# Per-node numbers spread over the partitions in groups of 512 columns, with the diagonals on GpSimd

## The chip, the cores and the metric

The kernel runs on one core of a Trainium2 chip. A core has five engines that run side by side: TensorE (PE in the profile, with its weight loads as PEld), VectorE (DVE), ScalarE (ACT), GpSimd (POOL) and SyncE (SP). They meet only through semaphores. Data lies in SBUF, 128 partitions wide; TensorE writes its results to PSUM, which has eight banks of 512 float columns in each partition. The metric is the device time of one execution in microseconds (us); less is better.

## What is computed

Four layers of a graph network over 6250 nodes with 128 features and 200000 edges. Each layer adds to x what it makes of the rectified layer norm of x:

```python
edge_index = jnp.stack([src, dst])
h = jnp.maximum(_layernorm(x, axis=-1), 0.0)
x = x + _L0_gnn_ref(h, edge_index, ...)   # GIN: sum over edges, two products, batch norm
h = jnp.maximum(_layernorm(x, axis=-1), 0.0)
x = x + _L1_gnn_ref(h, edge_index, ...)   # attention over edges
h = jnp.maximum(_layernorm(x, axis=-1), 0.0)
x = x + _L2_gnn_ref(h, edge_index, ...)   # three SAGE steps, mean over edges
h = jnp.maximum(_layernorm(x, axis=-1), 0.0)
x = x + _L3_gnn_ref(h, edge_index, ...)   # edge network and node network
```

Two places matter here. In the attention layer

```python
e = jax.nn.leaky_relu(a_src[src] + a_dst[dst], NEG_SLOPE)
e_max = jax.ops.segment_max(e, dst, num_segments=N)
e_exp = jnp.exp(e - e_max[dst])
```

every weight of an edge has the maximum of its target node subtracted. In the SAGE layer

```python
mean = agg / jnp.maximum(cnt, 1.0)[:, None]
```

every sum is divided by the number of edges that end at the node.

## The kernel before

The 6250 nodes are padded to 49 tiles of 128. Two layouts occur: node by partition (node p of tile t in partition p, a number per node being a column of a 128x49 array), and node by column (6272 columns, one for each node, the same in every partition or with features over partitions). An earlier stage has built the adjacency, counts of edges between pairs of nodes, so the attention layer and the SAGE layer are dense work over 6272 target columns.

Both need a number per node as a row that stands in every partition: the attention layer the largest score of each target (`s["mean"]`, from line 1665), the SAGE layer the inverse count (`s["start"]`, line 1769). `on_every_partition` (lines 1177 to 1189) makes such a row. For seven tiles at a time VectorE multiplies the identity by the column of numbers, which gives seven diagonals of 128x128 side by side (line 1180); TensorE multiplies them by a matrix of ones from the left, seven products of 128 columns (line 1185), so that every partition of the result holds the sum over partitions, that is the one number on the diagonal; VectorE copies the 896 columns out of PSUM (line 1188). Seven rounds make 6272 columns. There is one buffer for the diagonals and one for the result, and `relay` (above line 120) lets each step wait for the one before it on a single semaphore.

In the attention layer the row is written to `h` and then used twice (lines 1667 and 1668): `wide` becomes the row of target terms `wide2` minus it, and `wide2` becomes 0.2 times itself minus it. The stage behind (lines 1693 to 1755) goes through adjacency, target columns and source tiles with ScalarE, VectorE and TensorE, all of which wait at its start for the end of the block before: every `nc.Block()` ends with all engines meeting.

At the end of the attention layer VectorE scales `h`, adds a bias and adds the rectified result to x (line 1761), each an operation over 6272 columns. Then `layer_norm_in_halves` begins with `moments_of_nodes`: 49 statistics of 128 columns, in a loop of seven rounds of seven (line 1057), their aggregation (line 1064), a square root on ScalarE, and a stage by groups of four tiles on VectorE, ScalarE and TensorE. After it come line 1769 and the second use of `on_every_partition`, into `wide2`, and then a chain of small products that prepares weights (line 1773 and on) and the SAGE layer itself.

The order of work in each block is written out by hand, for each engine as its own program. No planner and no queue decides it.

## Time and profile before

| | |
|---|---|
| median of 3 runs | 7929.53 us (7927.18 to 7931.61) |
| the profiled execution | 7936.03 us, its span 7934.3 us |
| TensorE busy | 5757.7 us (73%) |
| VectorE busy | 5795.9 us (73%) |
| ScalarE busy | 2885.3 us (36%) |
| GpSimd busy | 2816.0 us (35%) |
| mean granted TensorE clock | 0.829 of full speed |

The page gives each engine's busy time as a share of the span, then the span in 40 equal slices with the busy share of each in tenths, then the costliest groups of instructions. The kernel is a sequence of stages with different limits, so the shares over the whole span say little about one stage; the timeline of a stage shows what waits for what. A row of the timeline is: start in us, duration in us, engine, line, operation, output<-inputs, shape, count, and in brackets how long the engine had been idle before and what ended that.

### The profile page before, as it was taken

How to read it: one execution, taken by the hardware profiler on the slowest of the kernel's cores; microseconds unless marked ns; L12 is line 12 of the kernel's file. 1: busy time of each engine (PE TensorE's matmuls, PEld its weight loads, DVE VectorE, ACT ScalarE, POOL GpSimd, SP SyncE). 2: the span in 40 equal slices, each digit the busy share in tenths (PEclk: the TensorE clock that was granted, in tenths of full speed). 3: DMA queues.
4: the chain of work that ended last, by engine and by line, in shares of the span. 5: the costliest groups of instructions: out<-in, count | busy, mean ns of one | idle time of the engine just before them, and what ended most of it. 6: DMA issues, size and time to landing. Idle time of an engine off the chain costs nothing. (4 is left out here: it accounts for less than half of the span.)

```text
span 7934.3 us, 125951 instructions
## 1 busy us (share of the span) xinstructions
PE 5757.7 (73%) x34171; PEld 3893.1 (49%) x34171; DVE 5795.9 (73%) x14393; ACT 2885.3 (36%) x6377; POOL 2816.0 (35%) x2821
## 2 busy tenths in 40 slices
PE   4777777787756676677730388858999977777779
PEld 4455555555532222222220277754445566666669
DVE  6888888888869898776669899982112267777779
ACT  0222222222237788445420188850000023333322
POOL 0577777777751260000000000000000066666655
PEclk9666666656569999899965699979999999999989
DMA  3233333333347666499949566636777777777777
GB/s 111 86 103 103 103 103 103 103 103 103 103 93 174 170 179 179 141 359 416 350 193 422 230 215 214 213 104 231 240 256 251 237 188 196 200 200 197 200 152 230
DMA packets 1025358, 1498.35 MB, mean 189 GB/s; under 512 B 110297, under 2 KB 701678, under 8 KB 1011260
## 3 DMA queue, kind: packets, MB, share of 16 engines
q1 hardware_dynamic: 764484, 1183.12, 45.9%
q0 software_dynamic: 85536, 167.71, 8.1%
q10 hardware_dynamic: 174682, 139.54, 6.3%
q8 instruction: 319, 5.23, 0.3%
q14 instruction: 337, 2.76, 0.1%
HBM read 1070.80 MB, written 419.13 MB: 188 GB/s over the span
## 5 line engine op out<-in xcount | busy, mean ns | idle before, releaser
L798 POOL DMA_INDIRECT bucketed<-arena,wide x1563 | 1544.5, 988 | 728.6 <-issue 712.8
L2258 PE MATMUL psum<-wide,arena 128*128 x4160 | 807.8, 335 | 308.7 <-DVE arena L2309 303.7
L2171 POOL DMA_INDIRECT arena<-table,src_i x832 | 816.6, 982 | 461.0 <-PE psum L2272 284.4
L2258 PEld LDWEIGHTS psum<-wide,arena 128*128 128x128 f32 x4160 | 655.9, 206 | 449.8 <-issue 386.4
L993 PE MATMUL psum<-arena 128*128 128x512 bf16 x2304 | 654.4, 413 | 290.7 <-DVE arena L938 218.0
L2099 POOL DMA_DIRECT2D table<-wide x13 | 9.6, 737 | 2405.5 <-DVE wide L1998 2405.5
L686 PE MATMUL psum<-w_edge,arena 128*128 128x256 f32 x1568 | 855.9, 645 | 0.0
L2309 DVE TENSOR_SCALAR arena<-wide,tile_first 128x128 f32 x2080 | 535.4, 305 | 305.2 <-ACT psum L2210 154.3
L1749 PE MATMUL psum<-sums,arena 128*128 128x129 f32 x4802 | 602.6, 281 | 156.5 <-DVE arena L1739 156.5
L691 PE MATMUL psum<-arena 128*128 128x49 bf16 x1568 | 353.5, 225 | 456.6 <-ACT wide L715 389.7
L938 DVE TENSOR_SCALAR arena<-sums 128x512 bf16<-128x512 int16 x2304 | 671.7, 367 | 0.0
L715 ACT CAST wide<-psum 49x49 f16<-49x49 f32 x1568 | 312.5, 199 | 971.9 <-PE psum L693 807.8
L1749 PEld LDWEIGHTS psum<-sums,arena 128*128 128x128 f32 x4802 | 556.3, 192 | 202.9 <-DVE arena L1739 202.9
L993 PEld LDWEIGHTS psum<-arena 128*128 128x128 bf16 x2304 | 235.0, 102 | 704.0 <-issue 527.0
L693 PE MATMUL psum<-arena 128*113 128x177 bf16 x1568 | 555.0, 354 | 0.0
L1937 PE MATMUL psum<-arena,h 128*128 128x512 f16 (+1 forms) x2548 | 542.2, 369 | 10.6 <-DMA arena<-halved 10.6
L2217 ACT ACTIVATE arena<-psum 128x128 f32<-128x128 f32 x832 | 229.8, 276 | 784.6 <-PE psum L2258 659.0
L1701 ACT ACTIVATE arena<-wide,s_a_mild 128x1280 f32<-128x1280 f32 (+1 forms) x245 | 326.7, 1334 | 439.7 <-PEq L115 439.7
L691 PEld LDWEIGHTS psum<-arena 128*128 128x128 bf16 x1568 | 169.5, 108 | 629.8 <-ACT wide L715 625.7
L1018 ACT COPY wide<-psum 128x512 f32<-128x512 f32 x637 | 370.3, 581 | 274.4 <-PE psum L993 236.6
L623 PE MATMUL psum<-blank 128*128 128x120 bf16 x1728 | 421.2, 260 | 18.7 <-PEq L115 18.7
L743 DVE SCALAR_TENSOR_TENSOR arena<-arena,wide,before_b 128x128 bf16<-128x128 bf16 x1568 | 427.7, 347 | 0.0
(499 smaller groups left out, 12213.0 us busy)
## 6 DMA issues: line engine op xcount, KB each, us to landing
arena<-halved SPq DMA_DIRECT2D x441, 384.0 KB, 3.8
arena<-adjacency SPq DMA_DIRECT2D x98, 1568.0 KB, 7.8
adjacency<-wide SPq DMA_DIRECT2D x588, 256.0 KB
arena<-adjacency SPq DMA_DIRECT2D x196, 640.0 KB, 3.9
arena<-adjacency SPq DMA_DIRECT2D x111, 768.0 KB, 7.9
halved<-arena SPq DMA_DIRECT2D x147, 384.0 KB, 7.8
wide<-bucketed ACTq DMA_DIRECT2D x208, 256.0 KB
arena<-bucketed SPq DMA_DIRECT2D x416, 128.0 KB
```

The costliest lines, as they stand in the source:

```text
L686: e.matmul(terms(k, c), lhsT=attr[k][:, at:at + P], rhs=W["edge"][:, :, :].rearrange("p c n -> p (c n)"), start=True, stop=True)
L691: e.matmul(psum[:, 0, 192:192 + TILES], lhsT=hot[k][:, c, by_low], rhs=hot[k][:, c, by_src], start=False, stop=True, skip_group_check=True)
L693: update = e.matmul(psum[0:SPAN, 0, 0:TILES + P], lhsT=hot[k][:, c, by_dst], rhs=hot[k][:, c, by_both], start=False, stop=True, skip_group ...
L743: e.scalar_tensor_tensor(same[k][:, c, :], drow[k][:, c * P:(c + 1) * P], tiles_in[:, ds(n * BODY + c, 1), 0], before_b[:, :], ALU.is_equa ...
L798: e.indirect_dma_start(bucketed, bass.IndirectOffsetOnAxis(ap=places[k][0:size, c:c + 1], axis=0), rows[k][0:size, c, :], None).then_inc(s ...
L938: e.tensor_scalar(hot_key[:, k % AHEAD, :], from_one[:, 0:GROUP * P], key_of[:, k:k + 1], None, op0=ALU.is_equal).then_inc(s_ready, 1)
L993: e.matmul(flat[:, ds((bucket[k] & (BANKS - 1)) * 512, 512)], lhsT=hot_src[at // BATCHED % batches_ahead][:, at % BATCHED // 2, :, at % 2] ...
L1749: last = e.matmul(psum[:, 4 * (r % 2) + c // 3, 129 * (c % 3):129 * (c % 3) + 129], lhsT=slots[n % 4][:, c * P:(c + 1) * P], rhs=node_rhs( ...
L1937: last = e.matmul(psum[:, 4 * (p % 2) + j, 0:width], lhsT=nodes[:, q, w, :], rhs=pieces[m % RING][:, 512 * j:512 * j + width], start=q == ...
L2171: e.indirect_dma_start(ring[:, k, c, :], None, table, bass.IndirectOffsetOnAxis(ap=src_i[:, chunk:chunk + 1], axis=0)).then_inc(s_got[k], 16)
L2258: e.matmul(flat[:, ds((chunk & 3) * 512 + 2048, P)], lhsT=hot[:, i % 8, :], rhs=table_in[:, ds(tile * P, P)], start=False, stop=True, skip ...
L2309: e.tensor_scalar(hot[:, i % 8, :], rows[:, ds((chunk[k] & 15) * P, P)], tile_first[:, ds(tile[k], 1)], None, op0=ALU.is_equal).then_inc(l ...
```

## The change

`on_every_partition` and its buffers go. What it did is written out at its two places, in groups of 512 columns (12 groups and one of 128): GpSimd makes the diagonals of four tiles in one of two buffers of 512 columns; TensorE makes one product of 512 columns into one of four banks of PSUM (banks 4 to 7); the taker reads PSUM. In the attention layer the taker is VectorE, whose two operations (subtraction, and scaled subtraction) read the group's columns from PSUM and no longer from `h`, so the copy out of PSUM goes, and the two operations over 6272 columns become thirteen pairs. For the inverse counts the taker is ScalarE, which copies to `wide2`; this work moves from behind the layer norm to the block in front of it, in which VectorE adds to x and makes the 49 statistics without a loop. GpSimd also scales the inverse counts there. `layer_norm_in_halves(measured=True)` then leaves the statistics out and begins with their aggregation. Six semaphores of the adjacency stage are used again (`build_free`).

```diff
--- before.py
+++ after.py
@@ -1020,9 +1020,11 @@
                         e.copy(psum[:, k, :], blank[:, :]).then_inc(s_clear, 1)
 
             return (Baton(s_turn, CHUNK_BLOCKS), Baton(s_turned, CHUNK_BLOCKS), Baton(s_found, BLOCKS),
-                    [Baton(s_stored[k], stored[k]) for k in range(BANKS)])
-
-        build_turn, build_turned, build_found, build_stored = build_adjacency()
+                    [Baton(s_stored[k], stored[k]) for k in range(BANKS)],
+                    [Baton(s_pick, BLOCKS), Baton(s_rows, BLOCKS), Baton(s_staged, BUCKETS), Baton(s_cols, 4),
+                     Baton(s_one, 2), Baton(s_ready, HITS), Baton(s_used, HITS + AHEAD)])
+
+        build_turn, build_turned, build_found, build_stored, build_free = build_adjacency()
 
 
         def tiles(n=TILES):
@@ -1050,14 +1052,15 @@
         def by_tiles(view, n):
             return view.rearrange("p (t f) -> p t f", t=n // P)
 
-        def moments_of_nodes():
+        def moments_of_nodes(measured=False):
 
             def stats(e, i):
                 for k in range(BATCH):
                     last = e.bn_stats(moments[:, ds(i * BATCH + k, 1), :].rearrange("p a s -> p (a s)"),
                                       x[:, ds(i * BATCH + k, 1), :].rearrange("p a f -> p (a f)"))
                 return last
-            run([("vector", stats, 1)], BATCHES)
+            if not measured:
+                run([("vector", stats, 1)], BATCHES)
 
             def aggregate(e, _):
                 for k in range(TILES):
@@ -1071,8 +1074,8 @@
 
         norm_high, norm_low = free_signals.pop(), free_signals.pop()
 
-        def layer_norm_in_halves():
-            moments_of_nodes()
+        def layer_norm_in_halves(measured=False):
+            moments_of_nodes(measured)
             run([("vector", lambda e, _: e.tensor_scalar(s["rstd"][:, :], s["rstd"][:, :], NODE_UNIT, None, op0=ALU.mult), 1)])
             done, rectified, flipped, by_feature = (moves[n] for n in ("vector", "scalar", "flipped", "by_feature"))
             normal = [part(arena, 512 * k, 512) for k in range(3)]
@@ -1171,22 +1174,6 @@
 
         s_stored = Baton(sem("s_stored"))
         table_nodes = table.rearrange("(i p) f -> p i f", p=P)
-        stage_at = 4608
-        stage = [part(arena, stage_at + 896 * k, 896).rearrange("p (t n) -> p t n", t=BATCH) for k in range(2)]
-
-        def on_every_partition(column, dest):
-
-            def diagonals(e, i):
-                return e.tensor_tensor(stage[0][:, :, :], ident[:, :].unsqueeze(1).broadcast_to(tiles(BATCH)),
-                                       column[:, ds(i * BATCH, BATCH)].unsqueeze(2).broadcast_to(tiles(BATCH)), ALU.mult)
-
-            def spread(e, i):
-                for c in range(BATCH):
-                    last = e.matmul(batch_psum(0)[:, c, :], lhsT=ones[:, :], rhs=stage[0][:, c, :], start=True, stop=True)
-                return last
-            run([("vector", diagonals, 1), ("tensor", spread, 1),
-                 ("vector", lambda e, i: e.tensor_copy(batch(dest, i), batch_psum(0)), 1)], BATCHES)
-
 
         slabs = [part(arena, SLAB * k, SLAB) for k in range(3)]
 
@@ -1663,10 +1650,33 @@
             run([("vector", top_wait, 1),
                  ("vector", lambda e, _: e.tensor_tensor(s["top"][:, :], s["top"][:, :], s["a_dst"][:, :], ALU.add), 1),
                  ("vector", lambda e, _: e.scalar_tensor_tensor(s["mean"][:, :], s["top"][:, :], SLOPE, s["top"][:, :], ALU.mult, ALU.max), 1)])
-            on_every_partition(s["mean"], h)
-            run([("vector", lambda e, _: e.tensor_tensor(part(wide, 0, NODES), part(wide2, 0, NODES), part(h, 0, NODES), ALU.subtract), 1),
-                 ("vector", lambda e, _: e.scalar_tensor_tensor(part(wide2, 0, NODES), part(wide2, 0, NODES), SLOPE, part(h, 0, NODES),
-                                                                ALU.mult, ALU.subtract), 1)])
+            diagonal = [part(arena, 512 * k, 512) for k in range(2)]
+            top_diag, top_row, top_taken = build_free.pop(), build_free.pop(), build_free.pop()
+            with nc.Block() as block:
+                @block.gpsimd
+                def _(e):
+                    for g, (a, n) in enumerate(dst_groups):
+                        if g >= 2:
+                            e.wait_ge(top_row.sem, top_row.at + g - 1)
+                        t, k = a // P, n // P
+                        e.tensor_tensor(diagonal[g % 2][:, 0:n].rearrange("p (t n) -> p t n", t=k), ident[:, :].unsqueeze(1).broadcast_to([P, k, P]),
+                                        s["mean"][:, t:t + k].unsqueeze(2).broadcast_to([P, k, P]), ALU.mult).then_inc(top_diag.sem, 1)
+
+                @block.tensor
+                def _(e):
+                    for g, (a, n) in enumerate(dst_groups):
+                        e.wait_ge(top_diag.sem, top_diag.at + g + 1)
+                        if g >= 4:
+                            e.wait_ge(top_taken.sem, top_taken.at + g - 3)
+                        e.matmul(psum[:, 4 + g % 4, 0:n], lhsT=ones[:, :], rhs=diagonal[g % 2][:, 0:n], start=True, stop=True).then_inc(top_row.sem, 1)
+
+                @block.vector
+                def _(e):
+                    for g, (a, n) in enumerate(dst_groups):
+                        e.wait_ge(top_row.sem, top_row.at + g + 1)
+                        e.tensor_tensor(part(wide, a, n), part(wide2, a, n), psum[:, 4 + g % 4, 0:n], ALU.subtract)
+                        e.scalar_tensor_tensor(part(wide2, a, n), part(wide2, a, n), SLOPE, psum[:, 4 + g % 4, 0:n],
+                                               ALU.mult, ALU.subtract).then_inc(top_taken.sem, 1)
 
             per = 10
             turns = [(per * r, min(per, TILES - per * r)) for r in range(-(-TILES // per))]
@@ -1758,16 +1768,50 @@
                  ("vector", lambda e, _: e.reciprocal(s["rden"][:, :], s["rden"][:, :]), 1),
                  ("vector", lambda e, _: e.tensor_tensor(h[:, :, :], h[:, :, :], s["rden"][:, :].unsqueeze(2).broadcast_to(tiles()), ALU.mult), 1),
                  ("vector", lambda e, _: e.tensor_tensor(h[:, :, :], h[:, :, :], row["L1_gnn_bias"][:, :].unsqueeze(1).broadcast_to(tiles()), ALU.add), 1),
-                 ("vector", lambda e, _: e.scalar_tensor_tensor(part(x, 0, NODES), part(h, 0, NODES), 0.0, part(x, 0, NODES), ALU.max, ALU.add), 1)])
+                 ])
+            mean_diag, mean_row, mean_taken = build_free.pop(), build_free.pop(), build_free.pop()
+            with nc.Block() as block:
+                @block.vector
+                def _(e):
+                    e.scalar_tensor_tensor(part(x, 0, NODES), part(h, 0, NODES), 0.0, part(x, 0, NODES), ALU.max, ALU.add).then_inc(relay_baton.sem, 1)
+                    e.wait_ge(relay_baton.sem, relay_baton.at + 1)
+                    for t in range(TILES):
+                        last = e.bn_stats(moments[:, t, :], x[:, t, :])
+                    last.then_inc(relay_baton.sem, 1)
+                    e.wait_ge(relay_baton.sem, relay_baton.at + 2)
+
+                @block.gpsimd
+                def _(e):
+                    e.tensor_scalar(s["start"][:, :], s["rcount"][:, :], 1.0 / COUNT_UNIT, None, op0=ALU.mult).then_inc(mean_diag.sem, 1)
+                    e.wait_ge(mean_diag.sem, mean_diag.at + 1)
+                    for g, (a, n) in enumerate(dst_groups):
+                        if g >= 2:
+                            e.wait_ge(mean_row.sem, mean_row.at + g - 1)
+                        t, k = a // P, n // P
+                        e.tensor_tensor(diagonal[g % 2][:, 0:n].rearrange("p (t n) -> p t n", t=k), ident[:, :].unsqueeze(1).broadcast_to([P, k, P]),
+                                        s["start"][:, t:t + k].unsqueeze(2).broadcast_to([P, k, P]), ALU.mult).then_inc(mean_diag.sem, 1)
+
+                @block.tensor
+                def _(e):
+                    for g, (a, n) in enumerate(dst_groups):
+                        e.wait_ge(mean_diag.sem, mean_diag.at + g + 2)
+                        if g >= 4:
+                            e.wait_ge(mean_taken.sem, mean_taken.at + g - 3)
+                        e.matmul(psum[:, 4 + g % 4, 0:n], lhsT=ones[:, :], rhs=diagonal[g % 2][:, 0:n], start=True, stop=True).then_inc(mean_row.sem, 1)
+
+                @block.scalar
+                def _(e):
+                    for g, (a, n) in enumerate(dst_groups):
+                        e.wait_ge(mean_row.sem, mean_row.at + g + 1)
+                        e.copy(part(wide2, a, n), psum[:, 4 + g % 4, 0:n]).then_inc(mean_taken.sem, 1)
+            relay_baton.at += 2
             return ([Baton(signal, 16 * len(range(k, len(work), 4))) for k, signal in enumerate(s_slot)]
                     + [Baton(signal, 16 * len(range(k, 2 * TILES, 3))) for k, signal in enumerate(s_piece)])
 
         attention_signals = attention()
 
 
-        layer_norm_in_halves()
-        run([("vector", lambda e, _: e.tensor_scalar(s["start"][:, :], s["rcount"][:, :], 1.0 / COUNT_UNIT, None, op0=ALU.mult), 1)])
-        on_every_partition(s["start"], wide2)
+        layer_norm_in_halves(measured=True)
 
         w_agg = W["L3_gnn_W1b"]
         run([("tensor", lambda e, _: e.transpose(psum[:, 0, 0:P], W["L3_gnn_W1b"][:, :], ident[:, :]), 1),
```

VectorE before, from the last small step of the scores to the next stage. `s_mean` holds the largest scores, `arena` the diagonals, `h` the row. The rows from L111 to the COMPARE_AND_BRANCH are one loop of seven rounds.

```order
L1665 SCALAR_TENSOR_TENSOR s_mean<-s_top 128x49 [waits relay]
L115 UNCONDITIONAL_BRANCH
L120 UNCONDITIONAL_BRANCH [waits barrier_Pool_Activation_PE_DVE_SP_release]
L1180 ISA [waits relay]
L1180 TENSOR_TENSOR arena<-ident,s_mean 128x896
L1188 ISA [waits relay]
L1188 COPY h<-psum 128x896
L111 COMPARE_AND_BRANCH
L1667 TENSOR_TENSOR wide<-wide,h 128x6272 [waits relay]
L1668 SCALAR_TENSOR_TENSOR wide<-wide,h 128x6272 [waits relay]
```

And VectorE now at the same place. `s_ready` is the semaphore that TensorE raises after each group's product; the two middle rows stand twelve times.

```order
L1652 SCALAR_TENSOR_TENSOR s_mean<-s_top 128x49 [waits relay]
L115 UNCONDITIONAL_BRANCH
L1673 UNCONDITIONAL_BRANCH [waits barrier_Pool_Activation_PE_DVE_SP_release]
L1677 TENSOR_TENSOR wide<-wide,psum 128x512 [waits s_ready]
L1678 SCALAR_TENSOR_TENSOR wide<-wide,psum 128x512
L1677 TENSOR_TENSOR wide<-wide,psum 128x128 [waits s_ready]
L1678 SCALAR_TENSOR_TENSOR wide<-wide,psum 128x128
```

The diagonals and the copies are gone from VectorE, and the two operations wait group by group for TensorE.

GpSimd now, from the transfers of the first layer (L1396) to those of the last but one (L2143); before, nothing stood between the two. `s_cols` and `s_staged` are the semaphores that GpSimd and TensorE raise in the second place.

```order
L1396 DMA heavy_rows<-arena 128x128 [waits gin_heavy]
L1662 TENSOR_TENSOR arena<-ident,s_mean 128x512 x2
L1662 TENSOR_TENSOR arena<-ident,s_mean 128x512 [waits s_ready] x10
L1662 TENSOR_TENSOR arena<-ident,s_mean 128x128 [waits s_ready]
L1785 TENSOR_SCALAR s_start<-s_rcount 128x49
L1791 TENSOR_TENSOR arena<-ident,s_start 128x512 [waits s_cols]
L1791 TENSOR_TENSOR arena<-ident,s_start 128x512
L1791 TENSOR_TENSOR arena<-ident,s_start 128x512 [waits s_staged] x10
L1791 TENSOR_TENSOR arena<-ident,s_start 128x128 [waits s_staged]
L2143 DMA table<-wide 128x4x128 [waits sage3_row] x12
```

From the third group on, a diagonal waits for the product of the group two before it.

VectorE now, at the end of the attention layer.

```order
L1770 TENSOR_TENSOR h<-h,r_L_gnn_bias 128x6272 [waits relay]
L115 UNCONDITIONAL_BRANCH
L1774 UNCONDITIONAL_BRANCH [waits barrier_Pool_Activation_PE_DVE_SP_release]
L1776 SCALAR_TENSOR_TENSOR x<-h,x 128x6272
L1779 BN_STATS moments<-x 128x6 [waits relay]
L1779 BN_STATS moments<-x 128x6 x48
L1773 UNCONDITIONAL_BRANCH [waits relay]
L120 UNCONDITIONAL_BRANCH [waits barrier_Pool_Activation_PE_DVE_SP_release]
L1067 BN_AGGR mean_var<-moments 128x2 [waits relay]
```

The operation on x, which stood in the same block as the bias, now opens the block of the statistics; GpSimd's rows with `s_start` lie in that block too.

## Rows read from the trace of the kernel before

**Rows 1.** The page's slices: GpSimd's busy tenths in 40 slices of the span.

```profile
POOL 0577777777751260000000000000000066666655
```

**Rows 2.** Groups by shape, VectorE, 3900 to 5500: count | busy us, mean ns | idle.

```profile
L1057 DVE BATCH_NORM_STATS2 moments<-x x98 | 23.5, 294 | 6.5 <-DVE moments L1057 5.1 <-PEq L115 0.7 <-PEq L1505 0.7
...
L1527 DVE TENSOR_TENSOR x<-x,psum 128x512 f32<-128x512 f32 x12 | 8.2, 688 | 3.8 <-PE psum L1520 3.8
```

**Rows 3.** Timeline, 4445 to 4545: start, duration, engine, line, operation.

```profile
4463.23 0.21 DVE L1665 SCALAR_TENSOR_TENSOR s_mean<-s_top 128x49 f32<-128x49 f32 x1
4464.06 1.09 DVE L1180 TENSOR_TENSOR arena<-ident,s_mean 128x896 f32<-128x896 f32 x1 [0.61 <-PEq L115]
...
4465.20 3.36 PE L1185 MATMUL psum<-arena,ones 128*128 128x128 f32 x14 [4.87 <-DVE arena L1180]
4468.70 1.09 DVE L1188 COPY h<-psum 128x896 f32 x1 [3.56 <-PE psum L1185]
...
4502.65 1.09 DVE L1188 COPY h<-psum 128x896 f32 x1 [3.55 <-PE psum L1185]
4504.06 6.69 DVE L1667 TENSOR_TENSOR wide<-wide,h 128x6272 f32<-128x6272 f32 x1 [0.32 <-PEq L115]
...
4517.78 2.62 ACT L1701 ACTIVATE arena<-wide,s_a_mild 128x1280 f32<-128x1280 f32 x2 [439.71 <-PEq L115]
```

**Rows 4.** Timeline, 5250 to 5480.

```profile
5277.62 6.69 DVE L1761 SCALAR_TENSOR_TENSOR x<-h,x 128x6272 f32<-128x6272 f32 x1
5285.04 1.69 DVE L1057 BATCH_NORM_STATS2 moments<-x  x7 [0.72 <-PEq L115]
...
5299.10 3.33 DVE L1064 BATCH_NORM_AGGREGATE mean_var<-moments 128x2 f32<-128x6 f32 x49 [0.64 <-DVEq L115]
...
5326.52 0.29 DVE L1086 TENSOR_TENSOR h<-arena,h 128x128 f16<-128x128 f32 x1 [0.30 <-ACT h L1115]
...
5367.48 0.44 PE L1773 MATMUL psum<-ident,w_L_gnn_W1b 128*128 128x128 f32 x1 [1.56 <-PEq L115]
```

**Rows 5.** Groups by shape, GpSimd, whole span.

```profile
L2354 POOL TENSOR_TENSOR wide<-wide,arena 128x128 f32 x208 | 142.0, 683 | 52.1 <-POOL wide L2354 48.1 <-ACT arena L2362 4.0
...
L2173 POOL TENSOR_TENSOR x<-x,r_L_gnn_b2b 128x6272 f32<-128x6272 f32 x1 | 13.4, 13389 | 0.0
...
L893 POOL TENSOR_TENSOR src_i<-h 128x416 f32<-128x416 f32 x4 | 3.8, 952 | 0.0
```

**Rows 6.** Timeline, float products of 512 columns, two stages before.

```profile
3967.70 3.75 PE L1455 MATMUL psum<-sums,w_L_gnn_W 128*128 128x512 f32 x4 [3.23 <-PEq L1308]
...
4059.23 10.69 PE L1561 MATMUL psum<-wide,arena 128*128 128x512 f32 x26
```

**Rows 7.** Windows: length, busy us (count) of PE, PEld, DVE, ACT, POOL, clock, DMA.

```profile
3968.00:3972.00 4.00, 4.00 (x5) 1.46 (x5) 0.00 (x0) 1.20 (x2) 0.00 (x0) 0.50 0.00 0
3972.00:3976.00 4.00, 4.00 (x10) 1.85 (x9) 1.38 (x2) 2.79 (x5) 0.00 (x0) 0.95 0.00 0
...
4060.00:4064.00 4.00, 4.00 (x11) 1.76 (x10) 0.00 (x0) 2.79 (x7) 0.00 (x0) 1.00 0.00 0
...
4463.00:4470.00 7.00, 3.36 (x14) 3.06 (x14) 2.66 (x5) 0.00 (x0) 0.00 (x0) 0.56 0.00 1
```

**Rows 8.** Timeline, GpSimd beside VectorE, 7655 to 7673 and 7780 to 7790.

```profile
7655.49 0.92 DVE L2309 TENSOR_SCALAR arena<-wide,tile_first 128x128 f32 x3 [1.21 <-PE psum L2258]
...
7656.71 14.39 DVE L2309 TENSOR_SCALAR arena<-wide,tile_first 128x128 f32 x2 [0.30 <-issue]
...
7657.62 13.39 POOL L2173 TENSOR_TENSOR x<-x,r_L_gnn_b2b 128x6272 f32<-128x6272 f32 x1
...
7785.96 0.69 POOL L2354 TENSOR_TENSOR wide<-wide,arena 128x128 f32 x1 [0.24 <-POOL wide L2354]
7786.26 0.28 DVE L2401 TENSOR_TENSOR h<-h,psum 128x128 f32 x1
...
7787.18 0.45 POOL L2354 TENSOR_TENSOR wide<-wide,arena 128x128 f32 x1 [0.53 <-ACT arena L2362]
```

## The prediction

> **What bounds the kernel now.** I read the page's slices first, then the groups by shape, then the timeline of the two places that the change touches. In the slices [rows 1] GpSimd (POOL) does nothing from the sixteenth to the thirty-second of 40 slices of 198 us; both places (4463 to 4518 us, 5278 to 5368 us) lie there, so whatever is given to GpSimd finds it free. The groups [rows 2] give two prices of VectorE (DVE): the statistics, 98 in two layers, 23.5 us together, and an operation of 512 columns with one input in PSUM, 0.69 us. The timeline shows why the places cost more than their work: everything is one chain, and one round of it [rows 3] is a diagonal (4464.06), the products on TensorE (4465.20, 3.36 us), a copy (4468.70), each waiting for the one before, while the other engines stand. A round is about 5.8 us, seven rounds fill 4464.06 to 4503.74 (the last copy, 4502.65 + 1.09), then two wide operations on VectorE (6.69 us each) end at 4517.48, and ScalarE (ACT), which begins the next stage, starts at 4517.78. No other work and no transfer lies beside this chain, so a microsecond taken from it is a microsecond off the span. The second place [rows 4] has the same seven rounds behind the layer norm: the layer norm's last VectorE operation ends at 5326.81 (5326.52 + 0.29), and the next stage's first product starts at 5367.48. Its statistics stand alone too: the wide operation on x starts at 5277.62, the first statistics at 5285.04, the aggregation at 5299.10.
>
> **Prices of what is new.** A diagonal of 128x512 on GpSimd is not in the trace. Two of its products of two tensors are [rows 5]: 0.952 us at 416 columns and 13.389 us at 6272. The line through both is 2.124 ns a column and 0.068 us at the start, so 512 columns take 0.068 + 512 x 0.002124 = 1.16 us. The 128-wide products take 0.683 us in the mean; four of them make 2.73 us, the upper bound. I take 1.16 us, since 416 columns are nearest to 512, and add about 0.1 us for the wait each carries: a pace of 1.25 us. A float product of 512 columns on TensorE is shown at both clocks [rows 6, 7]: two of them (four records) took 3.75 us in a stretch at a granted clock of 0.50, that is 1.2 GHz, and twelve and a quarter (26 records) took 10.69 us in one at 1.00, that is 2.4 GHz. So 0.87 us at the full clock and twice that, 1.75 us, at the half. On VectorE an operation with one input in PSUM takes 0.69 us at 512 columns [rows 2], 0.28 us at 128 [rows 8].
>
> **First place (the scores' maximum per node).** The end of the last small step is 4463.44 [rows 3]. GpSimd can start where VectorE's first diagonal started, at 4464.1, and is done with group 0 at 4465.3; TensorE starts at 4465.35, and its clock is then near the half, as it was for the chain's products there (0.56, rows 7). Its products now have no gap, and a stretch of products without a gap that began at 3967.70 at 0.50 was at 0.95 in the window 3972 to 3976 [rows 6, 7], so I count three groups at 1.75 us (to 4470.6) and the rest at 0.87 us. GpSimd keeps ahead (1.25 us against 1.75, and its two buffers only hold it back while TensorE is slow). From group 3 on VectorE is last: subtraction and scaled subtraction, 2 x 0.69 = 1.38 us a group. It does group 2 from 4470.7 to 4472.1, nine more groups in 12.4 us, the last of 128 columns in 0.55 us: 4485.0. ScalarE starts 0.3 us later, at 4485.3 against 4517.78. Gain: 32.5 us. If the clock stayed at the half for all groups it would be 30; if GpSimd needed 2.73 us a group, the chain would be 4464.1 + 12 x 2.73 + 0.7 for the last diagonal + 0.9 behind it + 0.3, that is 4498.8, and the gain 19. The stage behind is led by ScalarE and VectorE and starts as before.
>
> **Second place (inverse counts beside the statistics).** Removed are the rounds behind the layer norm: the next stage's first product comes about 0.65 us after 5326.81, as the first diagonal came 0.62 us after the last small step in rows 3, instead of at 5367.48. That is 40.0 us. The price is that the block with the statistics may end later. It gets a start of its own, so the wide operation moves from 5277.62 to about 5278.2 and ends at 5284.9. The 49 statistics run without the loop's gaps, at 23.5/98 = 0.24 us each, to 5296.8. Beside them GpSimd scales the inverse counts and makes the diagonals, and this is the place to ask who holds whom. The trace shows that VectorE and GpSimd can hold each other: two tensor_scalars of VectorE, just before 0.3 us each (0.92 for three), lasted 14.39 us together, to the moment when a GpSimd product of 13.39 us was over; and a 128-wide GpSimd product lasts 0.69 us where it began under VectorE's two-input operations, 0.45 us where it began ahead of one [rows 8]. An operation with one input in PSUM, on the other hand, took its 0.28 us while GpSimd worked [rows 8], so the first place is free of this. The wide operation here has two inputs in SBUF. I therefore let GpSimd wait for it until 5284.9. Then 0.2 us for the scaling of 49 columns and 0.25 for the wait on itself (52.1/208, rows 5), the first diagonal done at 5286.55. TensorE is at the half clock again: products to 5288.35, 5290.1, 5291.85; the diagonals 3 and 4 wait for them and end at 5291.3 and 5293.0. From there GpSimd is last: seven at 1.25 and a small one, 5302.25; product and copy of the last group 0.55 us, 5302.8; the aggregation 0.64 us later, as now after the last statistics (0.64 idle before 5299.10, so their end is 5298.46), at 5303.5. That is 4.4 us late, and the gain is 40.0 - 4.4 = 35.6 us.
>
> The Trainium skill (SBUF — State Buffer, "Who interferes with whom") says that a VectorE instruction with two SBUF inputs contends with a GpSimd instruction that reads SBUF, that the one which issues second is blocked until the first is done, and that a VectorE instruction with at most one SBUF input outside the two-port modes does not contend. By that rule the wide operation holds GpSimd and the statistics, which have one input, do not, and the gain in this place is 35.6 us; if the statistics were held as the tensor_scalars in rows 8 it would be 26.5 us, the first rival below. No row here has statistics beside GpSimd.
>
> **Sum.** 32.5 + 35.6 = 68.1 us. The profiled execution took 7936.03 us (span 7934.3), 6.5 us more than the median of the runs; the saving is taken from that execution (7867.9 there) and I apply it to the median of 7929.53: 7861.
>
> **Rivals.** (1) The statistics hold GpSimd too. For it speaks that an operation with one tensor in SBUF was held in rows 8. Then the 11.8 us of statistics and GpSimd's 0.45 + 12 x 1.16 + 0.35 = 14.7 us lie one behind the other from 5284.9: 5311.4, aggregation at 5312.6, 13.5 us late. Gain 26.5 + 32.5 = 59, time 7870.5. (2) Nobody holds anybody. GpSimd starts at 5278.3, its chain is done at 5296.2, VectorE's statistics at 5296.8 end the block, the aggregation starts at 5297.4, 1.7 us earlier than before. Gain 41.7 + 32.5 = 74.2, time 7855. (3) The diagonals are dear, as the 128-wide products are, 2.73 us: the aggregation at 5285.4 + 32.8 + 0.7 + 0.55 + 0.64 = 5320.1, 21 us late, gain 19 there and 19 in the first place, time 7891.5. Against it: a third of such a product is waiting for VectorE (0.69 against 0.45 us, rows 8). (4) The other side: reading a repeated column makes a diagonal so slow that GpSimd's chain is longer than the old rounds. First place: 4464.1 + 12.25p + 1.1 reaches 4517.78 at p = 4.3 us a group; second: 5285.4 + 12.25p + 1.2 reaches 5299.1 + 40.0 at the same p. At 5 us each place loses 8.7 us: 7947. The dearest row is 2.73 us, so this needs a cost that no row has. (5) The counts do not come to lie beside the statistics but wholly behind them; with GpSimd's order in the block free of any wait on VectorE I see no cause other than that of (1), and the price would be the same.
>
> **Chances.** The forecast with its own width (7857 to 7867, from the clock and from GpSimd's pace) 0.58; (1) with (5) 0.16; (2) 0.12; (3) 0.10; (4) 0.02; something in a later stage that takes the gain back 0.02. A measurement of this kernel can tell about 0.2% from no change, 16 us. So faster 0.96, the same 0.02, slower 0.02. The range goes from 7849 (case 2, with TensorE at the full clock from the first group and VectorE's pairs overlapping to 1.2 us, a gain of 36 + 42 = 78, and the runs' spread of 2 us) to 7886 (case 1 with a pace of 1.9 us, a gain of 17 + 29 = 46, and the spread) and leaves out most of (3).
>
> **What would show it.** GpSimd's 24 wide diagonals at 1.1 to 1.3 us each; TensorE's first three products of each place at 1.75 us, then shorter; in the first place VectorE's pairs at 1.4 us and idle only at the start, ScalarE's next stage some 22 us after the last small step instead of 54; in the second GpSimd's first operation ending just after the wide operation on x, the aggregation 4 to 5 us later against that operation than before, and nothing between layer norm and the next stage. The prediction is wrong if the diagonals take over 2 us, if a statistics operation takes over 0.3 us beside them, or if VectorE's pairs wait for TensorE to the end.

## The result, and the profile after

The changed kernel takes 7846.07 us in the median of 5 runs (7840.75 to 7852.06), the kernel before 7929.81 us in 5 runs beside it (7927.18 to 7931.61): a ratio of 0.9895, with a 95% interval from 0.988 to 0.9909, so 83.7 us less. A second measurement of both, for the experiments below, gave 7857.7 and 7930.36 us, 72.7 less. The prediction was 7861 us with a range from 7849 to 7886. The direction was right; the first measurement lies 3 us under the range and its gain 16 us over the forecast of 68.1; the second lies inside the range. The profiled execution took 7846.96 us (span 7845.1), 89.1 us less than the one before.

**First place.** The timeline of the kernel after, from the last small step (L1652) to ScalarE's first operation of the next stage (L1711); start and duration in us, then engine, line, operation and operands, and in brackets the idle time ahead with what ended it:

```profile
4438.87 0.21 DVE L1652 SCALAR_TENSOR_TENSOR s_mean<-s_top 128x49 f32<-128x49 f32 x1
4439.39 2.04 POOL L1662 TENSOR_TENSOR arena<-ident,s_mean 128x512 f32<-128x512 f32 x2 [497.39 <-ACTq L1655]
4440.48 15.99 PE L1671 MATMUL psum<-arena,ones 128*128 128x512 f32 x26 [4.55 <-POOL arena L1662]
...
4442.59 0.69 DVE L1677 TENSOR_TENSOR wide<-wide,psum 128x512 f32<-128x512 f32 x1 [3.52 <-PE psum L1671]
...
4446.01 0.69 DVE L1677 TENSOR_TENSOR wide<-wide,psum 128x512 f32<-128x512 f32 x1 [0.42 <-PE psum L1671]
...
4446.61 0.68 DVE L1678 SCALAR_TENSOR_TENSOR wide<-wide,psum 128x512 f32<-128x512 f32 x1
...
4447.21 0.68 DVE L1677 TENSOR_TENSOR wide<-wide,psum 128x512 f32<-128x512 f32 x1
...
4458.17 0.28 DVE L1678 SCALAR_TENSOR_TENSOR wide<-wide,psum 128x128 f32<-128x128 f32 x1
...
4458.74 2.62 ACT L1711 ACTIVATE arena<-wide,s_a_mild 128x1280 f32<-128x1280 f32 x2 [404.51 <-PEq L1655]
```

The rounds of [rows 3] are gone. From the end of the small step (4439.08) to ScalarE there are 19.7 us; in [rows 3] there were 54.3 (4463.44 to 4517.78). That is 34.7 us, where 32.5 were forecast. VectorE (DVE) waits for TensorE only for its first three groups, then runs without a gap.

**Second place.** The timeline of the kernel after, from the wide operation on x to the aggregation, and then the end of the layer norm with the next stage's first product:

```profile
5216.11 6.69 DVE L1776 SCALAR_TENSOR_TENSOR x<-h,x 128x6272 f32<-128x6272 f32 x1 [0.32 <-PEq L115]
5216.11 6.90 POOL L1785 TENSOR_SCALAR s_start<-s_rcount 128x49 f32<-128x49 f32 x1 [760.45 <-SPq L1773]
5222.83 9.57 DVE L1779 BATCH_NORM_STATS2 moments<-x 128x6 f32<-128x128 f32 x49
5223.10 2.04 POOL L1791 TENSOR_TENSOR arena<-ident,s_start 128x512 f32<-128x512 f32 x2
...
5233.75 2.12 PE L1800 MATMUL psum<-arena,ones 128*128 128x512 f32 x4 [0.18 <-POOL arena L1791]
...
5234.96 2.04 POOL L1791 TENSOR_TENSOR arena<-ident,s_start 128x512 f32<-128x512 f32 x2 [0.27 <-PE psum L1800]
...
5239.52 0.75 ACT L1806 COPY wide<-psum 128x512 f32<-128x512 f32 x2 [0.72 <-PE psum L1800]
5240.54 1.28 ACT L1071 ACT_TABLE_LOAD   x1 [0.27 <-PEq L1773]
5240.58 3.33 DVE L1067 BATCH_NORM_AGGREGATE mean_var<-moments 128x2 f32<-128x6 f32 x49 [8.18 <-PEq L1773]
...
5267.99 0.29 DVE L1089 TENSOR_TENSOR h<-arena,h 128x128 f16<-128x128 f32 x1 [0.31 <-ACT h L1118]
...
5268.60 0.45 PE L1817 MATMUL psum<-ident,w_L_gnn_W1b 128*128 128x128 f32 x1 [0.90 <-PEq L1083]
```

Nothing stands between the layer norm (its end is 5268.28) and the next stage any more: 0.3 us against 40.7 in [rows 4] (5326.81 to 5367.48), so 40.4 removed. The aggregation starts 24.5 us after the wide operation, 21.5 in [rows 4], and the block's own start costs 0.3: 3.3 us late. The gain is 37.1 us, forecast 35.6. GpSimd's (POOL's) first operation, on 49 columns, lasts to 0.2 us behind the end of VectorE's wide one, as the prediction had it; the statistics beside the diagonals are not slowed, 9.57 us for 49.

The granted clock of TensorE, two windows in the first place and one in the second, kernel after (window, its length, busy time and count of PE, PEld, DVE, ACT, POOL, then granted clock, share and GB/s of DMA):

```profile
4440.00:4446.00 6.00, 5.52 (x7) 2.31 (x8) 2.57 (x4) 0.00 (x0) 3.50 (x4) 0.50 0.01 1
4446.00:4458.00 12.00, 10.09 (x20) 2.85 (x19) 11.99 (x21) 0.00 (x0) 8.71 (x9) 0.99 0.00 0
5224.00:5229.00 5.00, 4.68 (x6) 1.74 (x6) 5.00 (x27) 1.26 (x3) 3.12 (x4) 0.61 0.00 0
```

In the first place the first three groups ran at 0.50, the lower of the two levels, 1.71 us each by VectorE's starts (4442.59, 4444.30, 4446.01); TensorE had worked without a gap since 4440.48 when the clock stood at 0.99. In the second place the lower level lasted for two groups only: ScalarE's copies start at 5226.30, 5228.01 and 5228.91, so the third group took 0.90 us.

**What the two places leave over.** 34.7 + 37.1 = 71.8 us of the profiled pair's 89.1. Some 17 us came from elsewhere. Two stages that the diff doesn't touch show most of it. First the edge stage, which runs 2200 us ahead of the change. GpSimd's indirect transfers there in the kernel before and then after (count, shortest, median and longest ns, first and last start), and then TensorE's products of the same stage, again before and after:

```profile
L798 POOL DMA_INDIRECT bucketed<-arena,wide x1563: 911/967/1212, 247.8 to 2287.3; - x196
```
```profile
L798 POOL DMA_INDIRECT bucketed<-arena,wide x1563: 909/958/1209, 247.5 to 2270.5; - x196
```
```profile
L686 PE MATMUL psum<-w_edge,arena x1568: 379/634/776, 237.5 to 2274.5; 128*128 128x256 f32 x196
```
```profile
L686 PE MATMUL psum<-w_edge,arena x1568: 378/634/777, 237.1 to 2257.9; 128*128 128x256 f32 x196
```

From the first product to the last, 2037.0 us before and 2020.8 after: 16.2 less. The median transfer is 9 ns shorter and the mean 11 ns (988 to 977), and GpSimd issues 1563 of them one behind the other: their busy time falls by 17.8 us (1544.5 to 1526.7), while GpSimd's idle time between them stays as it was (728.6 and 729.6). Then the last edge stage. GpSimd's products of two tensors there and what it waited for (us, times), before and then after:

```profile
L2354 POOL TENSOR_TENSOR wide<-wide,arena x208: 452/694/735, 7697.8 to 7891.1; 128x128 f32 x104
its engine sat idle before it (us, times) until:
  POOL wide L2354: 48.1, 200
  ACT arena L2362: 4.0, 8
```
```profile
L2398 POOL TENSOR_TENSOR wide<-wide,arena x208: 452/455/684, 7596.8 to 7801.9; 128x128 f32 x104
its engine sat idle before it (us, times) until:
  ACT arena L2406: 109.3, 205
```

This stage got longer, 193.3 to 205.1 us, though its GpSimd products got shorter, 694 to 455 ns in the median. The attention stage between the two places is 2.8 us shorter (745.7 to 742.9, from ScalarE's first operation to the end of its chain). So 71.8 + 16.2 + 2.8 - 11.8 = 79.0 us are placed. Of the other 10 of the pair, 7.7 lie between the edge stage's last product and the small step of the first place (2188.7 us before, 2181.0 after). Most of that looks like chance: e1 below, the kernel before once more, takes 2183.0 us there, and the profiled execution of the kernel before was itself 6 us slower than its median. The experiments ask whether the shifts of the named stages are chance too or belong to the program.

### The profile page after: what moved, and what is told of

Read it like the earlier page. It is cut to its first block and busy times, and to the rows that moved or that the text cites. A ratio compares the mean times of both kernels' runs of the same rounds, so it can differ in the third digit from the quotient of the medians.

```text
span 7845.1 us, 125434 instructions
## 1 busy us (share of the span) xinstructions
PE 5711.2 (73%) x34027; PEld 3835.3 (49%) x34027; DVE 5776.2 (74%) x14388; ACT 2890.7 (37%) x6390; POOL 2771.5 (35%) x2848
## 5 line engine op out<-in xcount | busy, mean ns | idle before, releaser
L798 POOL DMA_INDIRECT bucketed<-arena,wide x1563 | 1526.7, 977 | 729.6 <-issue 714.1
L686 PE MATMUL psum<-w_edge,arena 128*128 128x256 f32 x1568 | 839.0, 634 | 0.0
L1981 PE MATMUL psum<-arena,h 128*128 128x512 f16 (+1 forms) x2548 | 545.1, 370 | 9.9 <-DMA arena<-halved 9.9
L1711 ACT ACTIVATE arena<-wide,s_a_mild 128x1280 f32<-128x1280 f32 (+1 forms) x245 | 326.7, 1334 | 404.5 <-PEq L1655 404.5
L1326 PE MATMUL psum<-arena,h 128*128 128x512 f16 (+1 forms) x1274 | 306.6, 374 | 158.3 <-ACT arena L1385 158.2
```

The costliest lines, as they stand in the source:

```text
L686: e.matmul(terms(k, c), lhsT=attr[k][:, at:at + P], rhs=W["edge"][:, :, :].rearrange("p c n -> p (c n)"), start=True, stop=True)
L798: e.indirect_dma_start(bucketed, bass.IndirectOffsetOnAxis(ap=places[k][0:size, c:c + 1], axis=0), rows[k][0:size, c, :], None).then_inc(s ...
L1981: last = e.matmul(psum[:, 4 * (p % 2) + j, 0:width], lhsT=nodes[:, q, w, :], rhs=pieces[m % RING][:, 512 * j:512 * j + width], start=q == ...
```

## The experiments

The table has the two stages for every kernel, from the first to the last start of the lines shown above, with the transfers' median. "Dead" operations are operations of GpSimd whose result nobody reads.

| kernel | edge stage us | transfer ns | last edge stage us |
|---|---|---|---|
| before; again (e1) | 2037.0; 2040.3 | 967; 967 | 193.3; 193.1 |
| e2 first place alone | 2038.2 | 971 | 206.3 |
| e3 second place alone | 2021.3 | 958 | 193.0 |
| after; again (e4) | 2020.8; 2021.1 | 958; 959 | 205.1; 206.6 |
| e5 aggregation in block | 2020.8 | 958 | 206.6 |
| e6 and wide operation split | 2016.0 | 958 | 194.2 |
| e7; e16 dead scaling and 13 diagonals | 2022.2; 2020.5 | 958; 959 | 193.2; 193.3 |
| e8 after, 16-bit clearing | 2022.0 | 958 | 191.9 |
| e9 e5, 16-bit clearing | 2020.3 | 958 | 191.6 |
| e10 one dead TENSOR_SCALAR | 2037.6 | 967 | 193.6 |
| e11 one dead TENSOR_TENSOR | 2037.4 | 967 | 193.3 |
| e12 before, 16-bit clearing | 2037.2 | 967 | 191.8 |
| e13 13 dead diagonals | 2037.1 | 967 | 193.3 |
| e14 14 dead TENSOR_TENSOR | 2035.8 | 967 | 194.2 |
| e15 e2 and one dead TENSOR_TENSOR | 2037.0 | 967 | 206.6 |
| e17 22 dead TENSOR_TENSOR | 2037.4 | 969 | 193.2 |
| e18 after, scaling by TENSOR_TENSOR | 2040.5 | 969 | 206.8 |

### e1 to e4: chance or program

The kernel before once more, each place's change alone (its hunks of the diff, with the signals that both need), and the changed kernel once more.

> The kernel before, unchanged, timed and profiled once more. Two theories of the 17 us by which the profiled executions differ beyond the two places (72 of 89 us lie in them): A, the stages that the change does not touch wander from execution to execution of the same program; B, the changed program moves them, each time. In the first profile of before the last product of the edge stage (line 686) began at 2274.0 us, in that of after at 2257.5. A: this profile has it off 2274 by some 5 us or more, either way. B: at 2274 within 2 us. Time by both: the same as before, within 0.1%.

> The first place alone (the scores' maximum) as in the changed kernel, the second as before. A: 35 us faster than before (the distance from the last small step to ScalarE's next stage 19.9 us instead of 54.6), and the rest wanders, so 30 to 40 us in the medians. B: 35 plus up to 12 us if the untouched stages follow this edit, with the edge stage's last product near 2257 us.

> The second place alone (inverse counts beside the statistics), the first as before. A: 37 us faster than before (40.2 removed behind the layer norm, the aggregation 3.3 us later), 32 to 42 in the medians. B: 37 plus up to 12 us if the untouched stages follow this edit, with the edge stage's last product near 2257 us.

> The changed kernel once more. A: 72 us from the two places in the profile against the first profile of before, the untouched stages elsewhere than in the first profile of after (edge stage's last product off 2257.5 us by 5 us or more). B: at 2257.5 within 2 us. Median by both 7841 to 7852 us.

Measured, against 7930.36 us before: e1 7932.83 (ratio 1.0, 0.9991 to 1.001), e2 7911.55 (0.9975, 0.9966 to 0.9985), e3 7884.81 (0.9943, 0.9926 to 0.9959), e4 7857.7 (0.991, 0.9893 to 0.9926). So the first place alone gives 19 us and not 35, the second 46 and not 37. The places themselves did as before: from the start of the small step to ScalarE e2 has 19.1 us where the kernel before has 54.6. The table shows the rest: the edge stage is short wherever the second place's change is in, the last edge stage long wherever the first place's is (up to here), and the attention stage takes 742.8 to 742.9 us with the first place and 745.3 to 745.7 without.

For these three stages theory B, that the program moves them, holds in substance, and A does not. Its own bounds were too tight: the edge stage's last product began at 2277.3 us in e1 and at 2259.6 in e4, 3.3 and 2.1 us from the expected starts where 2 were allowed, but the two programs lie 16 apart. And the edge stage follows the second place's edit alone, so e2, for which A forecast 30 to 40 us and B 35 or more, missed both. The medians are not fully accounted for. Added up from the profiles against the first of before, e2's stages give some 24 us and e3's some 53, the medians 19 and 46; e4's median lies outside the 7841 to 7852 that both theories gave it. The changed kernel's two gains, 83.7 and 72.7 us, lie on either side of the 79.0 placed above.

### e5 and e6: who holds GpSimd, and a better order

e5 puts the aggregation behind the statistics, e6 cuts the wide operation as well:

```diff
+                    for t in range(TILES):
+                        last = e.bn_aggr(mean_var[:, t, :], moments[:, t, :])
...
-                    e.scalar_tensor_tensor(part(x, 0, NODES), part(h, 0, NODES), 0.0, part(x, 0, NODES), ALU.max, ALU.add).then_inc(relay_baton.sem, 1)
+                    for a, n in dst_groups:
+                        last = e.scalar_tensor_tensor(part(x, a, n), part(h, a, n), 0.0, part(x, a, n), ALU.max, ALU.add)
```

> The changed kernel with the 49 aggregations of the layer norm put into the block, right behind the 49 statistics on VectorE. In the changed kernel VectorE stood idle for 8.18 us between the last statistics and the first aggregation, because the block waits for GpSimd's chain, and the aggregation then took 3.33 us with the other engines waiting. If the block's end is set by GpSimd's chain (my theory), the aggregations (3.33 us) lie in that idle stretch, the layer norm's next step (the square root on ScalarE) follows the block's end by about 0.3 us in place of 3.4, and the stretch from the wide operation on x to the next stage's first product is 3.3 us shorter; the whole run comes to about 3 us under the changed kernel, and the untouched stages stay as the changed kernel has them. The rival, that VectorE's extra work beside GpSimd slows GpSimd's diagonals (1.04 us each), would show them longer and leave no gain.

> As the run before, and the wide operation on x (6.69 us, two inputs in SBUF) cut into 13 operations of 512 columns (some 0.55 us each). It asks why GpSimd's first operation, a scaling of 49 columns, lasted 6.90 us in the changed kernel. Theory L, that a two-input operation of VectorE holds GpSimd until it ends: the scaling now ends within about 1 us of the block's start, and the first diagonals start some 6 us earlier; as they read two inputs too, pieces and diagonals then take turns, and if each holds the other fully, VectorE's pieces end only at about 12 x (0.55 + 1.04) = 19 us after the block's start, 12 us later than now, and the block gets longer by about 8 us; if only GpSimd gives way the block gets shorter by up to 4. Rival S, that the 6.90 us are a start-up of GpSimd after 760 us without work: still 6.9 us, and the block's length is unchanged.

e5 took 7851.84 us (0.9898, 0.9882 to 0.9915). From the wide operation to the next stage's first product it has 50.7 us in place of 52.5: 1.8 us, not 3.3. The timeline of e5 says where the rest went:

```profile
5234.14 3.33 DVE L1783 BATCH_NORM_AGGREGATE mean_var<-moments 128x2 f32<-128x6 f32 x49
...
5241.51 0.76 ACT L1810 COPY wide<-psum 128x512 f32<-128x512 f32 x2 [0.41 <-PE psum L1804]
5242.53 1.28 ACT L1071 ACT_TABLE_LOAD   x1 [0.27 <-PEq L1773]
5243.83 0.34 ACT L1071 ACTIVATE s_rstd<-mean_var,eps 128x49 f32<-128x49 f32 x1
```

The aggregation is hidden as meant, but ScalarE's table load, 1.28 us, had lain beside it (5240.54 above, beside 5240.58) and now stands on the path: of the 3.33 us some 2 are left. e6 took 7853.26 us (0.9903, 0.9886 to 0.9919). Its timeline:

```profile
5212.93 15.15 DVE L1777 SCALAR_TENSOR_TENSOR x<-h,x 128x512 f32<-128x512 f32 x13 [0.32 <-PEq L115]
5212.94 0.90 POOL L1791 TENSOR_SCALAR s_start<-s_rcount 128x49 f32<-128x49 f32 x1 [760.43 <-SPq L1773]
5213.93 2.67 POOL L1797 TENSOR_TENSOR arena<-ident,s_start 128x512 f32<-128x512 f32 x2
...
5237.72 3.33 DVE L1785 BATCH_NORM_AGGREGATE mean_var<-moments 128x2 f32<-128x6 f32 x49
```

GpSimd's scaling went from 6.90 to 0.90 us after the same 760 us without work: it was no start-up, the wide operation held it. The pieces took 15.15 us in place of 6.69, so the holding goes both ways, and VectorE became the one that ends the block; the stretch is 54.6 us, 3.9 longer than in e5 (8 were estimated, with more diagonals falling among the pieces). The Trainium skill (SBUF — State Buffer, "Who interferes with whom") says that the port pair shared by VectorE and GpSimd is an exclusive lock, and that the order of issue decides who is blocked. e6 agrees: GpSimd's scaling, which started 0.01 us behind the first piece, lasted 0.90 us, where the same scaling by itself takes 0.36 (e10): the 0.54 more are about one piece and not all thirteen.

### e8, e9, e12: the last edge stage

The same instructions, the clearing at the stage's head done on 16-bit numbers, so that it takes 10.55 us in place of 5.32 (e8 from the changed kernel, e9 from e5, e12 from the kernel before):

```diff
-                    e.memset(odd_sums, 0.0).then_inc(s_odd, 1)
+                    e.memset(odd_sums.bitcast(bf16), 0.0).then_inc(s_odd, 1)
```

> The changed kernel, with one operation of GpSimd at the head of the last edge stage, the clearing of the odd sums, done on the same bytes as 16-bit numbers (twice the columns), so that the program has the same instructions in the same places and only this operation's length differs (5.33 us before, by the columns between 5.3 and 10.7). It asks what made the last edge stage 13 us longer (206 in place of 193 us) in every program that has the first place's change. Theory P, that the stage settles into one of two relations of GpSimd and VectorE, by the moment at which they start: the other start can settle it into the other one, 193 us with GpSimd's products at 0.69 us and waiting for themselves. Theory C, that the programs' instructions stand otherwise in memory: 205 to 207 us as in the changed kernel, with products of 0.455 us that wait for ScalarE's copies.

> The changed kernel with both edits that saved time so far: the 49 aggregations inside the block of the statistics, and the clearing of the odd sums on 16-bit numbers at the head of the last edge stage. The first saved 1.8 us between the wide operation on x and the next stage's first product (50.7 in place of 52.5), the second moved the last edge stage from 205 to 192 us for 5 us more ahead of it. If the start of GpSimd in that stage decides (theory P), the stage takes 192 to 194 us here too, and the profile's span is near 7845 - 10 = 7835 us. Theory C (the place of the code, which the aggregations move) would leave 205 to 207 us and a span near 7848. The timed runs: 7835 to 7845 us in the median by P, if the relation holds from execution to execution; if it falls by chance in each, they spread over 13 us like those of the other kernels.

> The kernel before with the clearing of the odd sums done on 16-bit numbers, the same instructions in the same places. Theory P, that GpSimd's start decides the relation in the last edge stage: the stage can leave its 193 us for the other relation, 205 to 207 us with products of 0.455 us that wait for ScalarE, or stay, as the later start lets all four copies stand ready in both kernels (in the changed kernel this start gave 192 us); the clearing takes 10.55 us in place of 5.32, so the span is 5 us longer or 18. Theory C, that the place of the code decides: 193 us, and GpSimd's products as before. The edge stage 2037 to 2040 us, since nothing ahead of it or in GpSimd's program length is changed.

Single executions: e8 7843.05 us, e12 7936.65 us. e9 took 7845.77 us in the median (0.9887, 0.9871 to 0.9904). In e8 GpSimd's products are back in the relation of the kernel before:

```profile
L2398 POOL TENSOR_TENSOR wide<-wide,arena x208: 452/694/753, 7606.2 to 7798.1; 128x128 f32 x104
its engine sat idle before it (us, times) until:
  POOL wide L2398: 48.8, 203
```

With not an instruction moved, the stage went from 205 to 192 us, and in e9 too; in e12 it stayed short, at 192. So a start of GpSimd 5.2 us later is enough to settle the stage the other way, and the place of the code is not what decides (theory C). How the first place's change, 3000 us earlier, brings the start that settles badly is not shown; e6, which has that change, settled well by itself. Its profiled execution took 7834.59 us, the other three 7851 to 7856: whether those settled the other way is not known, as one execution of each kernel is profiled. The whole time followed only in part: e9's span is 7844.1 us where 7835 were expected. Why the short products are the slow relation, VectorE's timeline shows, first before, then after:

```profile
7710.79 0.82 DVE L2393 TENSOR_TENSOR arena<-iota,dst_f 128x256 f32<-128x256 f32 x2
7711.53 0.27 DVE L2401 TENSOR_TENSOR h<-h,psum 128x128 f32 x1
7711.73 0.81 DVE L2393 TENSOR_TENSOR arena<-iota,dst_f 128x256 f32<-128x256 f32 x2
```
```profile
7650.32 0.81 DVE L2437 TENSOR_TENSOR arena<-iota,dst_f 128x256 f32<-128x256 f32 x2
7651.06 0.27 DVE L2445 TENSOR_TENSOR h<-h,psum 128x128 f32 x1
7651.26 0.92 DVE L2437 TENSOR_TENSOR arena<-iota,dst_f 128x256 f32<-128x256 f32 x2
7652.11 0.27 DVE L2445 TENSOR_TENSOR h<-h,psum 128x128 f32 x1
7652.31 0.82 DVE L2437 TENSOR_TENSOR arena<-iota,dst_f 128x256 f32<-128x256 f32 x2
```

VectorE has no idle time in these rows and sets the pace. Before, a turn is 0.94 us and it is GpSimd that is held (0.69 against 0.45 us), which costs nothing. After, every second pair of VectorE's operations is held instead, 0.92 against 0.81 us, and two turns take 1.99 us: 0.055 us a turn over 208 turns is 11.4 us.

### e7, e10, e11, e13 to e18: the edge stage

The dead operations stand in a block of their own, behind the wide operation on x and ahead of the layer norm in the kernel before:

```diff
+                e.tensor_scalar(s["start"][:, :], s["rcount"][:, :], 1.0 / COUNT_UNIT, None, op0=ALU.mult).then_inc(dead, 1)
+                e.wait_ge(dead, 1)
+                for g, (a, n) in enumerate(dst_groups):
...
+                    e.tensor_tensor(part(arena, 512 * (g % 2), n).rearrange("p (t n) -> p t n", t=k), ident[:, :].unsqueeze(1).broadcast_to([P, k, P]),
+                                    s["start"][:, t:t + k].unsqueeze(2).broadcast_to([P, k, P]), ALU.mult).then_inc(dead, 1)
```

e10 keeps the first two lines alone; e13 the diagonals alone; e11, e14, e17 and e18 have a product of the counts by themselves in place of the scaling (e17 with eight small products more; e18 is the changed kernel, which then leaves the scale out, so its result is another); e15 is e2 with that product ahead of its diagonals; e16 is e7 again.

> The kernel before with GpSimd's fourteen operations of the second place (the scaling and the thirteen diagonals) added there as work that nobody reads, in a block of their own; nothing else is changed. It asks what moved the edge stage, 2000 us earlier, by 16 us in every program that has the second place's change (1563 indirect transfers of GpSimd at a median of 958 ns in place of 967). Theory G, that it is GpSimd's own program (its length or the operations in it): the edge stage's products run from first to last in about 2021 us, the transfers at 958 ns. Rival D, that it is another engine's program or the loop taken out: 2037 to 2040 us and 967 ns. The block itself costs about 6.9 or 0.3 us for the scaling and 13 x 1.1 = 14.3 us for the diagonals, 15 to 21 us.

> The kernel before with a single operation added to GpSimd's program at the second place, the scaling of the inverse counts (one TENSOR_SCALAR of 49 columns, whose result nobody reads), in a block of its own. The fourteen dead operations moved the edge stage from 2037 to 2022 us and the transfers' median from 967 to 958 ns; the thirteen diagonals and their waits alone, in the kernel with the first place's change, did not (2038 us, 971 ns). If the operation's kind or any one instruction more is enough, 2021 us and 958 ns here; if it takes the length of the whole chain (or a certain position), 2037 to 2040 us and 967 ns. The block itself costs under 2 us.

> As the run before, with one TENSOR_TENSOR of 49 columns (the counts by themselves, result not read) in place of the TENSOR_SCALAR. Both programs are equally long. If the kind of operation matters, this one stays at 2037 to 2040 us and 967 ns while the TENSOR_SCALAR moves to 2021 us and 958 ns; if the length of GpSimd's program matters, both do the same.

> The kernel before with thirteen dead operations of GpSimd at the second place (the diagonals, made from the counts directly, without the scaling ahead of them). Fourteen (scaling and diagonals) moved the edge stage from 2037 to 2022 us; thirteen diagonals in the kernel with the first place's change alone did not (2038). Theory N, that the number of instructions in GpSimd's program decides: 2037 to 2040 us and a median of 967 ns for the indirect transfers. The rival, that the first place's other edits (on TensorE and VectorE) had hidden the shift there, or that any long chain does it: 2021 us and 958 ns.

> The kernel before with fourteen dead operations of GpSimd at the second place, all of them TENSOR_TENSOR: the scaling, a TENSOR_SCALAR, is replaced by a product of the counts by themselves. Theory N (the number of instructions): 2021 us and 958 ns, as with the TENSOR_SCALAR. The rival, that the shift needs the TENSOR_SCALAR together with the diagonals: 2037 to 2040 us and 967 ns.

> The kernel with the first place's change alone, with one dead operation of GpSimd more in that block (a product of 49 columns, whose result nobody reads), so that the block has fourteen. Theory N: the edge stage goes from 2038 to 2021 us and the whole run is about 16 us faster than the first place's change alone, near 7895 us for its 7911. The rival (another part of the second place's change moves the edge stage): 2037 to 2040 us, and 7911 us.

> The same program as the kernel before with the fourteen dead operations (scaling and thirteen diagonals), once more. With the scaling as a TENSOR_SCALAR the edge stage took 2022 us (958 ns), with a TENSOR_TENSOR in its place 2036 us (967 ns). If the program decides: 2021 us and 958 ns again. If the state falls by chance when a program is loaded: either of the two, 2021 or 2037 us.

> The kernel before with 22 dead operations of GpSimd, all TENSOR_TENSOR (the fourteen of the earlier run and eight small products more). If the length of GpSimd's program decides, and the TENSOR_SCALAR only counted for more than one, 22 are past the point: 2021 us and 958 ns. If it needs the TENSOR_SCALAR, or falls by chance: 2037 us and 967 ns (by chance either).

> The changed kernel with the scaling of the inverse counts (a TENSOR_SCALAR of GpSimd) replaced by a TENSOR_TENSOR, the counts by themselves: it leaves the scale out of the counts, so the values behind it are others. If the edge stage's 16 us need that TENSOR_SCALAR: 2037 us and 967 ns, and a time of some 7860 us; if the 27 operations are enough: 2021 us and 958 ns, and some 7846 us. The first operation of GpSimd should still last about 6.9 us, to the end of the wide operation on x.

Single executions: e7 7933.09 us, e10 7935.97, e11 7931.24, e13 7949.98, e14 7946.6, e16 7938.49, e17 7941.93, e18 7866.68. e15 took 7913.19 us in the median (0.9977, 0.9967 to 0.9986). The transfers of e7 and of e14, which differ in one operation 3000 us later:

```profile
L798 POOL DMA_INDIRECT bucketed<-arena,wide x1563: 909/958/1220, 247.7 to 2272.4; - x196
```
```profile
L798 POOL DMA_INDIRECT bucketed<-arena,wide x1563: 915/967/1208, 247.7 to 2287.0; - x196
```

Work that nobody reads moves the edge stage by 15 us (e7, and e16 on another chip), so it is GpSimd's program and nothing of the second place's other edits. My theory of a number of instructions fell: 22 of one kind do nothing (e17), nor does one more in e2 (e15), and e18 takes the 16 us from the changed kernel by exchanging a single operation. Neither does that operation do it alone (e10). What is shown is that the 16 us come with the TENSOR_SCALAR and the thirteen diagonals together: in all nine profiles that have both (seven programs) the transfers' busy time is 1524.5 to 1529.7 us, in the other eleven 1542.9 to 1546.7. The stage is over before any of them runs, so it can't be their work.

The later stage with 832 indirect transfers shows a second shift of this kind, the other way. Its transfers before, and then after:

```profile
L2171 POOL DMA_INDIRECT arena<-table,src_i x832: 938/944/7147, 6383.9 to 7656.6; - x167
```
```profile
L2215 POOL DMA_INDIRECT arena<-table,src_i x832: 946/952/7144, 6287.5 to 7555.4; - x167
```

Here the median is 944 to 946 ns in the ten profiles without the TENSOR_SCALAR and 952 or 953 in the ten with it, e10 among them: for this stage that one operation is enough, and it makes the transfers longer. The stage's length doesn't follow (1272.7 us before, 1267.9 after), as GpSimd also waits there, longest for TensorE (284 us before, 281 after). By what the program acts on the transfers was not found and stays open.

e18 has a finding of its own. Its first operation of GpSimd took 0.27 us, not the 6.9 I expected, and the diagonal behind it was held in its place, 7.37 us for 1.04:

```profile
5235.44 0.27 POOL L1785 TENSOR_TENSOR s_start<-s_rcount 128x49 f32<-128x49 f32 x1 [760.40 <-SPq L1773]
5235.45 6.80 DVE L1776 SCALAR_TENSOR_TENSOR x<-h,x 128x6272 f32<-128x6272 f32 x1 [0.32 <-PEq L115]
5235.78 7.37 POOL L1791 TENSOR_TENSOR arena<-ident,s_start 128x512 f32<-128x512 f32 x1
```

VectorE's wide operation there began 0.01 us behind that first one and lasted 6.80 us in place of 6.69: here VectorE, which came second, was the one to lose time.

## Why the prediction came out as it did

- **Where GpSimd is free, and what is removed**: right. The first place gave 34.7 us against 32.5; in the second 40.4 were removed against 40.0.
- **The diagonal's price**: 1.04 us for the forecast 1.16, by the line through [rows 5]; the pace in the second place is 1.15 us (2.30 for two) against 1.25. Rivals (3) and (4), dear diagonals, are out: no diagonal of 512 columns took more than 1.04 us in either place.
- **TensorE**: in the first place three groups at the lower clock, 1.71 us each against 1.75, the rest faster, as taken from [rows 6, 7]. In the second two groups and not three.
- **VectorE's pair**: mis-sized. Its operations last 0.68 us each, as [rows 2] had it, but the next one starts 0.60 us after the one before (4446.01, 4446.61, 4447.21 above). A pair costs 1.20 us and not 1.38; ten groups make 1.8 us of the first place's extra 2.2. The prediction had this only at the low end of its range.
- **Who holds whom**: right. The wide operation held GpSimd to its end and the statistics didn't; rivals (1), (2) and (5) are out, and e6 shows the hold by itself. Why VectorE's TENSOR_SCALARs of [rows 8] were held and the statistics not, no run here shows. The statistics took 0.195 us each from start to start for the forecast 0.24, which changed nothing, since GpSimd ended the block.
- **The sum for the two places**: 71.8 for 68.1 us, mostly from VectorE's pairs and a second block 1.1 us less late than forecast; 7929.8 - 71.8 = 7858 is inside the forecast's own width.
- **The step that failed** is the last one, "the saving is taken from that execution" and applied to the median: it puts every stage outside the two places at nothing. The edge stage gave 16.2 us, the attention stage 2.8, the last edge stage took 11.8: 7.2 us net. That 31 us of shifts, partly against each other, leave only so much is luck. The prediction gave a later stage that takes the gain back a chance of 0.02 and knew no stage that adds to it; so its low end stood on the two places alone. With these stages 7929.8 - 79.0 = 7851, which is still inside the range by 2 us. The last 4.7 of the 83.7 us lie in no stage that could be named, and their cause stays open; the two measurements of the changed kernel differ by 11.6 us, so this part may be chance. The signs of the shifts were not to be had from the trace of before. That there was room for them was: [rows 8] already showed GpSimd products of 0.69 and of 0.45 us in the last edge stage, and 1563 like instructions in a row make a few ns each into 16 us.

No version was shown to be better than the changed kernel: e5 (0.9898), e6 (0.9903) and e9 (0.9887) all lie between the ends of the intervals of its two measurements (0.988 to 0.9909, 0.9893 to 0.9926).
